# The router phase of a language-model kernel: masks, slots and the shared MLP of its four chunks written as one loop, and the shared result kept in a second table

### Which function is being tuned?

```python
logits = x_flat @ gate_weight.T
scores = jax.nn.sigmoid(logits)
sfc = scores + e_bias[None, :]
group_scores = jax.lax.top_k(sfc.reshape(T, NG, E // NG), 2)[0].sum(-1)   # 8 groups of 8
_, gidx = jax.lax.top_k(group_scores, TG)                                 # 4 groups stay
...
_, topk_idx = jax.lax.top_k(tmp, K)                                       # 8 experts of a token
topk_w = jnp.take_along_axis(scores, topk_idx, axis=1)
topk_w = topk_w / (topk_w.sum(-1, keepdims=True) + 1e-20) * SCALE
...
pos = jnp.arange(Sk) - offsets[sorted_e]                                  # rank among the expert's tokens
xe = jnp.zeros((E, CAP, H)).at[sorted_e, pos].set(tok_sorted, mode='drop')
h = silu(einsum('ech,efh->ecf', xe, w1)) * einsum('ech,efh->ecf', xe, w3)
ye = einsum('ecf,ehf->ech', h, w2)
...
out = jax.ops.segment_sum(vals * flat_w[:, None], flat_t, num_segments=T)
shared = silu(x @ shared_gate.T) * (x @ shared_up.T) @ shared_down.T
return out + shared                                                       # and added to h
```

### What was edited?

The work of the four chunks behind the logits becomes a loop of four passes on TensorE, ScalarE and VectorE; GpSimd's scatters and SyncE's transfers stay written out. In a pass TensorE does the up-projections of the shared MLP, the ranks, the count of taken places and the down-projection, all of the same chunk; before, the ranks and the count of a chunk came first, then the down-projection of the chunk before and the up-projections. The ranks have one buffer in PSUM where they had two. The result of the shared MLP is no longer added to `h` by VectorE: ScalarE copies it from PSUM into `shared` (the memory of `qn`, free by then), and SyncE stores it to `odd`. `h` is stored to `out` at the start of the router without a wait, and the 16 transfers that filled `odd` with zeros during the blocks are gone.

```diff
-            def sums_prepared(rows, n):
-                pool.dma_start(rows.rearrange("(r p) d -> p r d", p=P),
-                               nil[:, 0, 0:D].unsqueeze(1).to_broadcast([P, n // P, D])).then_inc(s_yz, 16)
-
-            ROWS, SUMS = SLOTS // ITEMS, T // ITEMS
+            ROWS = SLOTS // ITEMS
             with pool.Fori(0, ITEMS) as i:
                 for j in range(2):
                     pool.wait_ge(s_ve, 2 * i + j + 1)
                     pool.tensor_tensor(rstd[:, :], veps[:, :], mhalf[:, :], ALU.pow).then_inc(s_rs, 1)
                 slots_prepared(g["xe"][bass.ds(i * ROWS, ROWS), :], ROWS)
-                sums_prepared(g["odd"][bass.ds(i * SUMS, SUMS), :], SUMS)
             slots_prepared(g["xe"][SLOTS:SLOTS + CAP, :], CAP)
-            pool.wait_ge(s_yz, 16 * (2 * ITEMS + 1))
+            pool.wait_ge(s_yz, 16 * (ITEMS + 1))
...
+        shared = g["qn"][:, :, :, :].rearrange("p t h d -> p t (h d)")
...
-        pF = pG[:, 0, :, :].rearrange("p t e -> p (t e)")
-        pP = pb("m_pP", [P, 2, TPC, NEXP])
+        pF = pG[:, 0, :, :].rearrange("p t e -> p (t e)")[:, 0:TPC * TOPK]
+        pP = pb("m_pP", [P, TPC, NEXP])
...
             for l in range(NC):
-                sp.wait_ge(s_h, l + 1)
                 sp.dma_start(g["out"][l * CH:(l + 1) * CH, :].rearrange("(j p) d -> p j d", p=P),
                              h[:, l * TPC:(l + 1) * TPC, :]).then_inc(s_ho, 16)
+            for l in range(NC):
+                sp.wait_ge(s_sh, l + 2)
+                sp.dma_start(g["odd"][l * CH:(l + 1) * CH, :].rearrange("(j p) d -> p j d", p=P),
+                             shared[:, l * TPC:(l + 1) * TPC, :]).then_inc(s_so, 16)
             sp.wait_ge(s_ho, 16 * NC)
+            sp.wait_ge(s_so, 16 * NC)
...
-                    pool.wait_ge(s_ix, t // TPC + 1)
+                    pool.wait_ge(s_ix, t // TPC + 2)
                 scatter(0)
                 if t % TPC == 0:
-                    pool.wait_ge(s_kc, t // TPC + 1)
+                    pool.wait_ge(s_kc, t // TPC + 2)
...
             def shared_up(l):
-                if l:
-                    pe.wait_ge(s_hd, l)
+                pe.wait_ge(s_hd, l + 1)
                 for f in range(KS):
                     for i, wt in enumerate((sgate, sup)):
                         for k in range(KD):
-                            last = pe.matmul(pA[2 * f + i][:, :], wt[:, k, f * P:(f + 1) * P], xT[:, k, l * CH:(l + 1) * CH],
+                            last = pe.matmul(pA[2 * f + i][:, :], wt[:, k, f * P:(f + 1) * P], xT[:, k, bass.ds(l * CH, CH)],
                                              start=(k == 0), stop=(k == KD - 1))
                     last.then_inc(s_a, 1)
 
+            def ranks(l):
+                pe.wait_ge(s_m, l + 1)
+                pe.wait_ge(s_ix, l + 1)
+                for j in range(TPC):
+                    pe.matmul(pP[:, j, :], before[:, :], Mb[:, j, :], start=True, stop=False)
+                    for i in range(j):
+                        pe.matmul(pP[:, j, :], ones_b[:, :], Mb[:, i, :], start=False, stop=False)
+                    last = pe.matmul(pP[:, j, :], ones_b[:, :], cum[1], start=False, stop=True)
+                last.then_inc(s_p, 1)
+
+            def taken_counted(l):
+                pe.wait_ge(s_v8, l + 1)
+                pe.wait_ge(s_kc, l + 1)
+                pe.matmul(pF, ones_b[:, :], v8b[:, :], start=True, stop=True).then_inc(s_f, 1)
+
             def shared_down(l):
-                pe.wait_ge(s_hd, l + 1)
-                if l:
-                    pe.wait_ge(s_h, l)
+                pe.wait_ge(s_hd, l + 2)
+                pe.wait_ge(s_sh, l + 1)
                 for j in range(TPC):
...
             pe.wait_ge(s_c, 8)
+            pe.sem_inc(s_d, 1)
             for l in range(NC):
                 transposed(l)
                 logits(l)
-            for l in range(NC):
+            pe.wait_ge(s_sc, NC)
+            with pe.Fori(0, NC) as l:
+                shared_up(l)
                 ranks(l)
                 taken_counted(l)
-                if l:
-                    shared_down(l - 1)
-                shared_up(l)
-            shared_down(NC - 1)
+                shared_down(l)
...
-            for l in range(NC):
-                if l:
-                    act.wait_ge(s_hd, l)
+            act.sem_inc(s_sh, 1)
+            with act.Fori(0, NC) as l:
+                act.wait_ge(s_hd, l + 1)
                 for f in range(KS):
                     act.wait_ge(s_a, KS * l + f + 1)
                     act.activation(sg[:, f, :], pA[2 * f][:, :], ACT.Sigmoid).then_inc(s_sg, 1)
+                act.wait_ge(s_d, l + 2)
+                for i in range(2):
+                    last = act.activation(shared[:, bass.ds(l * TPC + 2 * i, 2), :],
+                                          pR[i][:, :].rearrange("p (a b) -> p a b", a=2), ACT.Copy)
+                last.then_inc(s_sh, 1)
...
-            def shared_hidden(l):
+                dve.tensor_scalar(kall[:, bass.ds(l * TPC, TPC)], kcnt[:, :], 16.0 * KSTEP, None, ALU.mult)
+                dve.tensor_copy(g["ksteps"][0:1, bass.ds(l * TPC, TPC)], kcnt[:, :]).then_inc(s_kc, 1)
+
+            def shared_hidden(l, link):
                 for f in range(KS):
                     dve.wait_ge(s_sg, KS * l + f + 1)
                     last = dve.tensor_tensor(sgg[:, f, :], sg[:, f, :], pA[2 * f][:, :], ALU.mult)
                 link(last)
-                if l:
-                    dve.wait_ge(s_d, l)
+                dve.wait_ge(s_d, l + 1)
                 for f in range(KS):
                     last = dve.tensor_tensor(hid[:, f, :], sgg[:, f, :], pA[2 * f + 1][:, :], ALU.mult)
                 last.then_inc(s_hd, 1)
 
-            def shared_added(l):
-                dve.wait_ge(s_d, l + 1)
-                for i in range(2):
-                    rows = h[:, l * TPC + 2 * i:l * TPC + 2 * i + 2, :]
-                    last = dve.tensor_tensor(rows, rows, pR[i][:, :].rearrange("p (a b) -> p a b", a=2), ALU.add)
-                last.then_inc(s_h, 1)
-
+            PRE, LINKS = 1, 27
+            chain = Chain(dve, s_dve)
+            for signal in (s_hd, s_ix, s_kc):
+                dve.sem_inc(signal, 1)
...
-            for l in range(NC):
-                masked(l)
-                placed(l)
-                if l >= 2:
-                    shared_added(l - 2)
-                if l >= 1:
-                    shared_hidden(l - 1)
-            dve.wait_ge(s_kc, NC)
-            link(dve.tensor_reduce(kall[:, NT:NT + 1], kall[:, 0:NT], AX.X, ALU.add))
+            dve.wait_ge(s_sc, 1)
+            with dve.Fori(0, NC) as l:
+                chain = Chain(dve, s_dve, PRE + LINKS * l)
+                dve.wait_ge(s_sc, l + 1)
+                masked(l, chain.link)
+                placed(l, chain.link)
+                shared_hidden(l, chain.link)
+                assert chain.n == LINKS, chain.n
+            dve.wait_ge(s_kc, NC + 1)
+            chain = Chain(dve, s_dve, PRE + LINKS * NC)
+            chain.link(dve.tensor_reduce(kall[:, NT:NT + 1], kall[:, 0:NT], AX.X, ALU.add))
             dve.tensor_copy(g["kwait"][:, :], kall[:, NT:NT + 1]).then_inc(s_kw, 1)
-            shared_added(NC - 2)
-            shared_hidden(NC - 1)
-            shared_added(NC - 1)
-            dve.wait_ge(s_h, NC)
```

More of the change, by code:

```diff
@@ L1582, in router_phase @@
         s_d = sem("m_down_done")
-        s_h = sem("m_h_added")
+        s_sh = sem("m_shared_copied")
+        s_so = sem("m_shared_stored")
         block = ctx.enter_context(nc.Block())
@@ L1718, in _ @@
                     act.activation(sg[:, f, :], pA[2 * f][:, :], ACT.Sigmoid).then_inc(s_sg, 1)
+                act.wait_ge(s_d, l + 2)
[3 more added lines that the diff above has]
+                last.then_inc(s_sh, 1)
         @block.vector
         def _(dve):
-            chain = Chain(dve, s_dve)
-            link = chain.link
             def rows_normalised(l):
@@ L1728, in rows_normalised, with masked @@
                 last.then_inc(s_xn, 1)
-            def masked(l):
-                dve.wait_ge(s_sc, l + 1)
-                scores = score[:, l * TPC:(l + 1) * TPC, :]
+            def masked(l, link):
+                scores = score[:, bass.ds(l * TPC, TPC), :]
                 link(dve.tensor_tensor(sfc[:, :, :], scores, ebias[:, :].unsqueeze(1).to_broadcast([P, TPC, NEXP]), ALU.add))
@@ L1766, in masked, with placed @@
                 link(dve.tensor_tensor(w[:, :, :], scores, M[:, :, :], ALU.mult))
-            def placed(l):
+            def placed(l, link):
                 link(dve.tensor_reduce(wsum[:, :], w[:, :, :], AX.X, ALU.add))
@@ L1774, in placed @@
                 dve.wait_ge(s_p, l + 1)
-                ranks = pP[:, l % 2, :, :]
+                ranks = pP[:, :, :]
                 dve.tensor_tensor(slot[:, :, :], ranks, first[:, :].unsqueeze(1).to_broadcast([P, TPC, NEXP]), ALU.add)
```

(25 more changed lines are left out.)

### What did one profiled run look like?

How to read it: one execution, slowest core, us unless ns; L and a number is a source line. 1 busy time by engine, 2 the same in 40 slices (tenths; PEclk the granted TensorE clock), 3 DMA queues, 4 the chain that set the end, 5 groups by cost and what they waited for, 6 DMA issues and landing times. The chain is left out here.

```text
span 1494.4 us, 16803 instructions
## 1 busy us (share of the span) xinstructions
PE 1177.9 (79%) x4789; PEld 671.0 (45%) x4789; DVE 706.9 (47%) x1941; ACT 574.4 (38%) x925; POOL 315.9 (21%) x321
## 2 busy tenths in 40 slices
PE   2656999999999999999998654549999666237772
PEld 2432444444444444444444343426666543125652
DVE  1215556644556644556644147547664577112221
ACT  1234445555455555445552211316555200013431
POOL 6700000000000000000000002010000157727674
PEclk9777999999999999999999867859999678759997
DMA  1020001211011111011111100297660022139996
GB/s 16 7 86 0 25 14 61 74 67 39 20 46 67 67 39 60 22 60 58 39 39 39 48 8 8 84 159 111 99 93 1 24 88 74 59 105 222 219 227 130
DMA packets 59013, 101.06 MB, mean 68 GB/s; under 512 B 12202, under 2 KB 39284, under 8 KB 58706
## 3 DMA queue, kind: packets, MB, share of 16 engines
q1 hardware_dynamic: 38786, 59.81, 17.0%
q0 software_dynamic: 20176, 40.65, 10.2%
HBM read 59.40 MB, written 53.00 MB: 75 GB/s over the span
## 5 line engine op out<-in xcount | busy, mean ns | idle before, releaser
L428 PE MATMUL b_ring<-b_H,b_w 128*128 128x512 f32 x512 | 224.8, 592 | 0.0
L428 PE MATMUL b_ring<-b_X1T,b_w 128*128 128x512 f32 x512 | 223.4, 594 | 0.0
L622 POOL TENSOR_TENSOR b_rstd<-b_veps,b_mhalf 128x4 f32<-128x4 f32 x32 | 32.6, 1018 | 706.8 <-DVE b_veps L69 706.8
L428 PE MATMUL b_ring<-XT,b_wqkv 128*128 128x512 f32 x384 | 174.6, 598 | 7.3 <-DMA b_wqkv<-in_wqkv 7.3
L428 PEld LDWEIGHTS b_ring<-b_X1T,b_w 128*128 128x128 f32 x512 | 96.4, 191 | 116.3 <-issue 109.5
L428 PEld LDWEIGHTS b_ring<-b_H,b_w 128*128 128x128 f32 x512 | 96.1, 190 | 115.3 <-issue 115.3
L578 ACT ACTIVATE b_H<-b_ring,b_cur 128x512 f32<-128x512 f32 x128 | 87.9, 687 | 76.9 <-PE b_ring L428 69.8
L1401 DVE TENSOR_REDUCE a_nmax<-a_pA 128x2 f32<-128x512 f32 x128 | 84.8, 689 | 62.8 <-PE a_pA L1262 62.1
L428 PEld LDWEIGHTS b_ring<-XT,b_wqkv 128*128 128x128 f32 x384 | 71.3, 192 | 86.0 <-issue 78.0
L679 DVE RECIPROCAL b_rec<-b_den 128x1024 f32<-128x1024 f32 x16 | 104.9, 6553 | 0.6
L1382 ACT ACTIVATE a_ET<-a_pB 128x512 f32<-128x512 f32 x128 | 75.0, 597 | 52.8 <-PE a_pB L1283 50.5
(11 more groups left out here) (282 smaller groups left out, 1852.1 us busy)
## 6 DMA issues: line engine op xcount, KB each, us to landing
xe<-b_nil POOLq DMA_DIRECT2D x16, 1284.0 KB, 5.3
x_wt<-in_wexp SPq DMA_DIRECT2D x32, 384.0 KB, 4.2
x_rows<-xe SPq DMA_DIRECT2D x32, 321.0 KB, 4.6
b_w<-in_w SPq DMA_DIRECT2D x8, 1024.0 KB, 5.3
a_left<-qparts SPq DMA_DIRECT2D x64, 128.0 KB, 5.2
a_right<-qparts SPq DMA_DIRECT2D x64, 128.0 KB, 8.5
b_wqkv<-in_wqkv SPq DMA_DIRECT2D x4, 768.0 KB, 4.7
qparts<-q_part SPq DMA_DIRECT2D x24, 128.0 KB, 2.0
```

Source lines behind the costliest of these rows:

```text
L428: last = pe.matmul(bank[:, :], lhsT(k), rhs(k), start=(k == 0), stop=(k == n_k - 1))
```

### How fast was the old version?

| | us |
|---|---|
| time, median of 3 runs (lowest to highest) | 1499.53 (1497.13 to 1506.3) |
| time of the profiled execution | 1496.06 |
| its span on the core | 1494.4 |
| TensorE busy (share of span) | 1177.9 (79%) |
| VectorE busy | 706.9 (47%) |
| ScalarE busy | 574.4 (38%) |
| GpSimd busy | 315.9 (21%) |
| GpSimd's scatters of the router (L1618), 84 of them: busy, and idle time ahead of them | 82.5, 57.7 |

### What was predicted before the run?

The prediction took GpSimd's back-to-back scatters to bound the router, with the expert phase behind them. A first scatter about 10 us later, all else about 0, gave 1499.5 + 10 = 1509.5 us, between 1502 and 1515.

### What happened to the run time?

Slower: a run takes 0.68% more time than it did.

| | before | changed |
|---|---|---|
| time, median (lowest to highest), 23 runs each | 1498.43 us (1495.44 to 1508.22) | 1508.64 us (1503.85 to 1514.84) |
| ratio to before, 95% interval | | 1.0068 (1.0053 to 1.0082) |
| time of the profiled execution | 1496.06 us | 1508.25 us |
| its span | 1494.4 us | 1506.6 us |
| GpSimd's scatters: busy, and idle time ahead of them | 82.5, 57.7 us | 82.6, 65.1 us |

The change makes the kernel slower by 10.2 us, between 7.9 and 12.3 us (the interval of the ratio times 1498.43).

What follows compares the result with a forecast made beforehand.

Steps and rivals of the forecast that it cites:

- The router ends with GpSimd's scatters, and these run back to back: Router's end: 84 indirect transfers on GpSimd, 1.29 us each, no wait at chunk borders; the expert phase begins only behind them.
- The first scatter comes 10 us later: Router, chunk 0: up-projection ahead of the ranks adds 9.4 us, TensorE's wait for all scores 0.8, about 10 us together.
- this could take the sum to 8: Router, chunk 0: a warmer clock on the up-projection could cut the first scatter's delay from about 10 us to 8.
- A chunk in the loop takes 20 to 22 us, less than the 27 of its scatters: Router, later chunks: the stricter loop may take 20 to 22 us each, under 27, so scatters stay back to back.
- The 17 us a chunk: Router, kernel before: two chunks took 33.7 us between slot writes on VectorE, read as 17 us each.
- The zero fills give about 0: Blocks' phase: dropping the second table's zero fills gains about 0, since TensorE is the busy engine there.
- The strongest way for the forecast to be wrong: Earlier phase or instruction waits: missing fills or shorter program save as much as the late scatter costs; 1498 us, no separate chance.

### Why was the prediction right, and where its sum was off?

The forecast was 1509.5 us, 10 us slower; measured were 1508.64 us, 10.2 us slower (7.9 to 12.3). The main cause is the one that it named: in a pass of the loop TensorE does the shared MLP's up-projection ahead of the ranks, so for chunk 0 the slots, and with them GpSimd's whole row of scatters, start later, by 9.6 us on average over the profiles. With the ranks put back ahead of the up-projection the changed kernel took 1503.4 us (ratio 1.0017 to the kernel before). With nothing but the up-projection of chunk 0 moved ahead, the kernel before took 1512.25 us (ratio 1.0082).

Point by point:

- *The router ends with GpSimd's scatters, and these run back to back.* So they did: 83 steps of 1.29 us before and after, 106.82 and 106.93 us in all, with one wait for VectorE ahead of the first. The DMA page of the Trainium skill ("DMA: Bandwidth & Descriptors", section "SWDGE vs HWDGE vs iDMA") says that GpSimd's cores compute the descriptors of its transfers in software. No row shows that computing by itself; it fits the trace in so far as each scatter holds GpSimd for 0.97 us and the next begins 0.30 us behind it.
- *The first scatter comes 10 us later: 9.4 for the up-projection and 0.8 for the wait for scores.* The wait measured 0.76 us, the up-projection 8.36: in the changed kernel more of it ran at the higher clock, and its first two groups took 3.38 and 1.88 us instead of 3.76 and 2.39. The forecast had said that this could take the sum to 8. Over all profiles, the four with the up-projection first show 44.51 to 46.01 us from the router's start to the first scatter (mean 45.1), the three with the order of before and written out 34.86 to 36.79 (mean 35.5): 9.6 us. The first profile of the kernel before and that of the changed one alone show 44.53 - 36.79 = 7.74, because TensorE's clock rose at another moment. In the stretch from 1200 to 1205 us the granted clock was 0.50, the lower level of 1.2 GHz, in the kernel before and 0.84 on average in the changed one, so the last logits took 2.00 us instead of 3.68. It was not the change that did this: a second profile of the kernel before has 2.00 as well, and against that one the first scatter comes 44.53 - 34.86 = 9.67 us later. The Trainium skill ("TensorE: Matmul & The Clock Gate", section "What's actually happening") says that the point at which the clock rises differs between runs of one kernel; these two profiles of the kernel before agree, 1.68 us apart on the same matmuls.
- *A chunk in the loop takes 20 to 22 us, less than the 27 of its scatters.* It took 20.1 us, and no later chunk waited. The 17 us a chunk that the forecast read for the kernel before is a mean of 14.6 and 19.1, and the last chunk there took 20.4, so the stricter order cost the later chunks next to nothing. The loop itself cost nothing that shows in the time: with the three loops written out the changed kernel took 1508.83 us (ratio 1.0071, between 1.0045 and 1.0097, against 1.0068). In the profiles it adds about 0.5 us ahead of the first scatter.
- *The zero fills give about 0.* This term was mis-sized. From the start of the blocks to the start of the attention, four profiles without the fills are 2.4 us shorter on average than four with them, with no overlap. The blocks themselves, where TensorE is the busy engine, are no shorter (759.7 us without the fills, 759.3 with them), as the forecast had it. But their end waits for the transfers: from the last normalisation on GpSimd to the next phase it takes 861.48 - 849.95 = 11.53 us before and 861.16 - 851.23 = 9.93 after, and 1.7 us less on average over the profiles, as GpSimd issues one transfer less and waits less behind it. Another 1.1 us lie behind that, mostly in the first layer's experts, where TensorE's clock rose earlier without the fills (0.92 instead of 0.50 from 885 to 895 us); why is open.

That the total came out within a microsecond is in part luck: the miss on the fills did not show, because the rest of the sum was short by about as much. The parts from the profiles are 9.6 for the first scatter, -2.4 for the fills, and about 1.2 for the expert phase (173.95 us on average in the four kernels with the changed code, 172.80 in the four profiles with that of before). That makes 8.4 us, inside the measured 7.9 to 12.3. Why the expert phase should take 1.2 us longer was not tried, and one profile of each kernel is thin ground for it; what of the remaining 1.8 us is chance is open as well.

The strongest way for the forecast to be wrong was that the fills and the shorter program save as much as the late scatter costs. The fills did save something, but a quarter of it. By the time alone even that is not shown: the kernel before without the fills took 1498.9 us (ratio 0.9995, between 0.9970 and 1.0019).

### What carries over to other kernels?

When a phase ends with a long row of issues on one engine, look for the chain that releases the first issue: here, what was put into that chain moved the end of the row by as much (the scatters took 106.7 to 107.1 us in all eight profiles), and what ran behind it was free, since a chunk's 20 us of work stayed below its scatters' 27. A loop makes every pass alike, so work that used to fill a gap behind the first step may land ahead of it; order the body by what the consumer outside the loop waits for first.

An effect of half a per cent is not to be read from one pair of profiles: in two profiles of the same code the first scatter stood 1.9 us apart, 1.7 of it from the moment of the clock's rise, and the attention took between 196.3 and 204.6 us in eight profiles.

### What did the runs show of the hardware?

- With the DMA engines full (share 1.05 to 1.06), the same loads of the attention's opening moved at 140 to 165 GB/s from one execution to the next, 163 and 150 in two profiles of one kernel. From the start of the attention to the copy with which GpSimd follows TensorE's first result there, it took 49.46 us at 165 GB/s and 54.93 at 140.
- In the first profile of the kernel before, TensorE's clock stayed at the lower level (0.50) through the 20 us from 1180 to 1200 us, with TensorE's matmuls busy for 16.48 of them; when it rose differed between executions of the same code (last logits in 3.68 or 2.00 us). In two of eight profiles it fell to 0.50 for the last products of the attention, which then ended some 3 us later.
